# Token numbers of sorted places: matmuls of one-hot rows in place of indirect scatters

## The edit

The load that clears the list, the scatters, the load of the list and its transpose are gone. VectorE writes one-hot rows instead: for each of the row's two places, the tile number's one-hot row times the row number (`tile_hot`, in `OH0`) and the place within the tile as a one-hot row (`place_hot`, `OH1` and `OH2`). 22 accumulating matmuls (`RW`) sum their products to the table of 128 places by 29 tiles. Gathers of tiles 0 and 1 move from `END_STEPS` to the last but one step of `LAST_STEPS`, and the transposes `FW72` and `FW73` move to the step ahead of it.

```diff
-    ["low3a", "A0", "max_A0", "SC1", "FW00", "FW01"],
+    ["low3a", "A0", "max_A0", "FW00", "FW01"],
     ["B0", "max_B0", "low3b", "FW02", "FW03"],
-    ["MX0", "SC2", "FW10"],
-    ["T0a", "exp0a", "PV3", "FW11"],
-    ["T0b", "exp0b", "high0a", "FW12", "FW13"],
+    ["MX0", "OH0", "FW10"],
+    ["T0a", "exp0a", "PV3", "OH1", "FW11"],
+    ["T0b", "exp0b", "high0a", "OH2", "RW", "FW12", "FW13"],
...
-    ["MX3", "SC9", "FW71"],
-    ["T3a", "exp3a", "SC10", "FW72", "FW73"],
+    ["MX3", "FW71", "FW72", "FW73"],
+    ["T3a", "exp3a", "SG0", "SG1"],
     ["T3b", "exp3b", "high3a", "PV2", "high3b", "PL"],
...
-END_STEPS = [["low3a", "SI", "SG0", "SG1", "SG2", "SG3", "low3b", "ST0", "ST1"]] + [
+END_STEPS = [["low3a", "SG2", "SG3", "low3b", "ST0", "ST1"]] + [
...
+        def dve_hot(dve, part):
...
+            if part == 0:
+                over = [P, EARLY, SLOT_TILES]
+                numbers = tile_no[:].unsqueeze(1).to_broadcast(over)
+                dve.wait_ge(y_stored, 16 * EARLY)
+                dve.wait_ge(placed, 1)
+                step(dve.tensor_scalar(place_f[:], slot_f[:], 1.0 / P, 1.0, ALU.mult, ALU.add), 1)
+                for i in range(2):
+                    step(dve.tensor_tensor(tile_hot[:, i], place_f[:, i].unsqueeze(2).to_broadcast(over), numbers,
+                                           ALU.is_ge), 2 + 4 * i)
+                    step(dve.tensor_reduce(tiles_up[:, i], tile_hot[:, i], AXIS.X, ALU.add), 3 + 4 * i)
+                    step(dve.tensor_tensor(tile_hot[:, i], tiles_up[:, i].unsqueeze(2).to_broadcast(over), numbers,
+                                           ALU.is_equal), 4 + 4 * i)
+                    step(dve.tensor_tensor(tile_hot[:, i], tile_hot[:, i], token[:].unsqueeze(2).to_broadcast(over),
+                                           ALU.mult), 5 + 4 * i)
+                step(dve.scalar_tensor_tensor(place_f[:], tiles_up[:], -float(P), slot_f[:], ALU.mult, ALU.add), 10)
+            else:
+                over = [P, EARLY, P]
+                dve.tensor_tensor(place_hot[:, part - 1], place_f[:, part - 1].unsqueeze(2).to_broadcast(over),
+                                  place_no[:].unsqueeze(1).to_broadcast(over), ALU.is_equal).then_inc(hot_ready, 1)
...
-        def pool_scatter(pool, t):
...
-            for i in range(2):
-                pool.indirect_dma_start(ids_dram[:, :], bass.IndirectOffsetOnAxis(ap=slot_i[0:n, i, t:t + 1], axis=0),
-                                        token[0:n, t:t + 1], None).then_inc(scattered[t % 4], 16)
...
             if j == 0:
                 pool.wait_ge(y_stored, 16 * EARLY)
                 pool.wait_ge(chunk_out, its[B - 1].done("FW73"))
-                pool.wait_ge(chunk_out, its[B].done("SI"))
+                pool.wait_ge(chunk_out, its[B - 1].done("RW"))
...
-            all_scattered(sp)
-            sp.dma_start(slot_rows, ids_dram.rearrange("(j p) o -> j (p o)", p=P)).then_inc(ids_loaded, 16)
...
-            elif kind == "SI":
-                pe.wait_ge(ids_loaded, 16)
-                last = pe.transpose(f[:, 0:SLOT_TILES], slot_rows, ident[0:SLOT_TILES, 0:SLOT_TILES])
+            elif kind == "RW":
+                for i in range(2):
+                    pe.wait_ge(hot_ready, i + 1)
+                    for t in range(EARLY):
+                        rows = slice(0, tile_rows(t)[1])
+                        last = pe.matmul(f[:, 0:SLOT_TILES], place_hot[rows, i, t], tile_hot[rows, i, t],
+                                         start=i + t == 0, stop=i + t == EARLY)
```

More of the change, by code:

```diff
@@ L87 @@
 CHUNKS = ("X1T", "X2T", "SQ", "SK", "CQ", "SV", "SO", "OP", "TT", "TP")
-CHUNK_KINDS = ("CX", "CK", "CV", "SS", "SP", "MX", "PV", "BV", "FX", "FG", "FW", "FL", "FR", "ST", "SI", "GT", "BS")
+CHUNK_KINDS = ("CX", "CK", "CV", "SS", "SP", "MX", "PV", "BV", "FX", "FG", "FW", "FL", "FR", "ST", "RW", "GT", "BS")
 def is_chunk(name):
@@ L119 @@
 GATE_EXTRA = {10: ["FS10"], 11: ["FN10"], 12: ["FX10"], 13: ["FL10"], 14: ["RT00", "RE0"], 15: ["RT01"], 16: ["RT02"],
-              17: ["RT03", "RP"], 18: ["FR"], 19: ["SC0"]}
+              17: ["RT03", "RP"], 18: ["FR"]}
 LAST_STEPS = [
-    ["low3a", "A0", "max_A0", "SC1", "FW00", "FW01"],
+    ["low3a", "A0", "max_A0", "FW00", "FW01"],
     ["B0", "max_B0", "low3b", "FW02", "FW03"],
-    ["MX0", "SC2", "FW10"],
-    ["T0a", "exp0a", "PV3", "FW11"],
-    ["T0b", "exp0b", "high0a", "FW12", "FW13"],
+    ["MX0", "OH0", "FW10"],
+    ["T0a", "exp0a", "PV3", "OH1", "FW11"],
+    ["T0b", "exp0b", "high0a", "OH2", "RW", "FW12", "FW13"],
     ["A1", "max_A1", "low0a", "high0b", "FW20", "FW21"],
     ["B1", "max_B1", "low0b", "scale_heads", "FW22", "FW23"],
-    ["MX1", "SC3", "FW30", "FW31"],
-    ["T1a", "exp1a", "SC4", "TT", "FW32"],
-    ["T1b", "exp1b", "high1a", "PV0", "SC5", "FW33", "FW40"],
+    ["MX1", "FW30", "FW31"],
+    ["T1a", "exp1a", "TT", "FW32"],
+    ["T1b", "exp1b", "high1a", "PV0", "FW33", "FW40"],
     ["A2", "max_A2", "low1a", "high1b", "TP", "FW41"],
     ["B2", "max_B2", "low1b", "FW42", "FW43"],
-    ["MX2", "SC6", "FW50", "FW51"],
-    ["T2a", "exp2a", "SC7", "GZ", "FW52", "FW53"],
-    ["T2b", "exp2b", "high2a", "PV1", "SC8", "FW60", "FW61"],
+    ["MX2", "FW50", "FW51"],
+    ["T2a", "exp2a", "GZ", "FW52", "FW53"],
+    ["T2b", "exp2b", "high2a", "PV1", "FW60", "FW61"],
     ["A3", "max_A3", "low2a", "high2b", "FW62", "FW63"],
     ["B3", "max_B3", "low2b", "FW70"],
-    ["MX3", "SC9", "FW71"],
-    ["T3a", "exp3a", "SC10", "FW72", "FW73"],
+    ["MX3", "FW71", "FW72", "FW73"],
+    ["T3a", "exp3a", "SG0", "SG1"],
     ["T3b", "exp3b", "high3a", "PV2", "high3b", "PL"],
@@ L171 @@
     [f"ST{j}" for j in range(SLOT_TILES)])
-FFN_KINDS = ("FS", "FN", "FX", "FL", "FG", "FW", "FR", "RT", "RE", "RP", "PL", "SC", "SI", "SG", "ST", "SM", "BV", "GZ", "EB", "G3", "GT", "BS")
+FFN_KINDS = ("FS", "FN", "FX", "FL", "FG", "FW", "FR", "RT", "RE", "RP", "PL", "OH", "SG", "ST", "SM", "BV", "GZ", "EB", "G3", "GT", "BS", "RW")
 class Iteration:
@@ L348, in build_layer @@
         xn_dram = nc.dram_tensor("xn_scratch", (EARLY_ROWS, D), F32, kind="Internal").ap()
-        ids_dram = nc.dram_tensor("ids_scratch", (SLOTS, 1), F32, kind="Internal").ap()
         ys_dram = nc.dram_tensor("ys_scratch", (SLOTS, D), F32, kind="Internal").ap()
@@ L370, in build_layer @@
         token, row_of = sb("token", [P, EARLY]), sb("row_of", [P, SLOT_TILES], mybir.dt.int32)
-        slot_rows = y_kept[0:SLOT_TILES, 3, 0:P]
+        kept16 = y_kept[:].bitcast(F16).rearrange("p i d -> p (i d)")
+        place_hot = kept16[:, 0:2 * EARLY * P].rearrange("p (i t s) -> p i t s", i=2, t=EARLY)
+        tile_at = 2 * EARLY * P
+        tile_hot = kept16[:, tile_at:tile_at + 2 * EARLY * SLOT_TILES].rearrange("p (i t j) -> p i t j", i=2, t=EARLY)
         route_all = sb("route_all", [P, 5 * TILES * E])
@@ L381, in build_layer @@
         picked16 = sb("picked16", [P, EARLY + 1, E], F16)
-        steps, tile_no, upto = sb("steps", [P, EARLY]), sb("tile_no", [1, SLOT_TILES]), sb("upto", [P, E, E])
+        steps, tile_no, upto = sb("steps", [P, EARLY]), sb("tile_no", [P, SLOT_TILES]), sb("upto", [P, E, E])
         first_of = sb("first_of", [P, EARLY, E])
@@ L388, in build_layer @@
         slot_i = sb("slot_i", [P, 2, EARLY], mybir.dt.int32)
+        place_no = sb("place_no", [P, P])
+        tiles_up, place_f = sb("tiles_up", [P, 2, EARLY]), sb("place_f", [P, 2, EARLY])
         g_pick, g_part = sb("g_pick", [P, 2, EARLY, E]), sb("g_part", [P, 2, EARLY])
@@ L397, in build_layer @@
         y_stored = sem("y_stored")
-        ids_loaded = sem("ids_loaded")
         e_loaded = [sem(f"e_loaded{e}") for e in range(E)]
@@ L409, in build_layer @@
         place_step, experts_ready = sem("place_step"), sem("experts_ready")
-        ring_zeroed, slots_zeroed = sem("ring_zeroed"), sem("slots_zeroed")
-        scattered = [sem(f"scattered{i}") for i in range(4)]
+        hot_step, hot_ready = sem("hot_step"), sem("hot_ready")
         slots_loaded = [sem(f"slots_loaded{i}") for i in range(4)]
@@ L435, in load_y @@
             sp.wait_ge(x2_stored, 16 * ((at + n - 1) // L + 1))
-            if t == 0:
-                sp.wait_ge(slots_zeroed, 16)
             if 2 <= t < EARLY:
@@ L450, in build_layer @@
         FIRST_SUM = 3
-        PLACE_CONSTS = 9
+        PLACE_CONSTS = 10
         def store_sum(sp, t):
@@ L468, in store_slots @@
             sp.dma_start(ys_dram[j * P:(j + 1) * P], slots_out[:, j % 4]).then_inc(slots_stored[j % 4], 16)
-        def all_scattered(engine):
-            for i in range(4):
-                engine.wait_ge(scattered[i], 32 * ((EARLY - i + 3) // 4))
         def ffn_sync(sp):
@@ L628, in place_experts @@
         def place_experts(dve, step):
-            step(dve.tensor_tensor(past[:], tile_no[:].unsqueeze(2).to_broadcast([1, SLOT_TILES, E]),
-                                   tiles_end[0:1].unsqueeze(1).to_broadcast([1, SLOT_TILES, E]), ALU.is_ge))
```

(17 more changed lines are left out.)

## The program it belongs to

```python
def _L0_ffn_ref(x, gate_w, gate_b, expert_w, expert_b):
    gates = softmax(einsum('bsh,eh->bse', x, gate_w) + gate_b)
    top_gates, top_idx = lax.top_k(gates, 2)
    expert_out = einsum('bsh,eoh->bseo', x, expert_w) + expert_b
    selected = take_along_axis(expert_out, top_idx[..., None], axis=2)
    return (selected * top_gates[..., None]).sum(axis=2)

x = x + self_attention(layernorm(x))
x = x + cross_attention(layernorm(x), ctx)
x = x + _L0_ffn_ref(layernorm(x), ...)
```

## Baseline

| | |
|---|---|
| median of 3 runs | 1262.45 us (1260.8 to 1264.01) |
| span of the profiled execution (no separate time of it is recorded) | 1270.8 us |
| TensorE busy | 1184.1 us (93%) |
| VectorE busy | 837.1 us (66%) |
| ScalarE busy | 641.6 us (50%) |
| GpSimd busy | 760.8 us (60%) |
| TensorE busy, 1050.00 to 1069.00 | 11.16 of 19.00 us |
| TensorE busy, 1103.00 to 1113.00 | 7.60 of 10.00 us, granted clock 0.50 |
| TensorE busy, 1113.00 to 1124.40 | 2.52 of 11.40 us, granted clock 0.50 |
| TensorE busy, 1141.00 to 1264.00 | 123.00 of 123.00 us, granted clock 1.00 |

### One profiled run, no edit

How to read it: one execution, slowest core, us unless ns; L and a number is a source line. 1 busy time by engine, 2 the same in 40 slices (tenths; PEclk the granted TensorE clock), 3 DMA queues, 4 the chain that set the end, 5 groups by cost and what they waited for, 6 DMA issues and landing times.

```text
span 1270.8 us, 43310 instructions
## 1 busy us (share of the span) xinstructions
PE 1184.1 (93%) x19108; PEld 805.5 (63%) x19108; DVE 837.1 (66%) x1472; ACT 641.6 (50%) x942; POOL 760.8 (60%) x720
## 2 busy tenths in 40 slices
PE   4789999999999999999999999999999877679998
PEld 4456667676767676767676767576757555445554
DVE  4658686768676767777777777777777584533437
ACT  4335565656565656464746464656565544423310
POOL 1436676666667665758575757575757465453225
PEclk9799999999999999999999999999999997779999
DMA  8010101010101010110101010102020434037537
GB/s 304 2 43 2 44 8 44 10 52 17 53 17 52 17 44 17 44 42 27 49 20 51 19 52 9 45 16 61 9 64 5 131 91 78 3 107 228 171 119 232
DMA packets 39276, 76.32 MB, mean 60 GB/s; under 512 B 3906, under 2 KB 15540, under 8 KB 39092
## 3 DMA queue, kind: packets, MB, share of 16 engines
q1 hardware_dynamic: 34308, 60.20, 15.1%
q0 software_dynamic: 4784, 13.35, 3.8%
HBM read 56.90 MB, written 16.64 MB: 58 GB/s over the span
## 4 chain that ended last, share of the span: by engine, by line
PE 84%; POOL 5%; DVE 4%; issue 2%; DMA 2%; ACT 2%; another core or an unknown queue 0%; SPq 0%; POOLq 0%; ACTq 0%; DVEq 0%
PE psum L327 54%; PE psum L891 7%; PE psum L1006 7%; PE psum L991 5%; PE psum L909 2%; PE psum L868 2%; PE psum L860 1%; DMA bank<-in_L_attn_Wv 1%; PE psum L936 1%; POOL cT L692 1%; PE psum L876 1%; PE psum L824 1%; POOL w_cross_p L692 1%; DVE xT L1156 1%; POOL bank L1447 1%
## 5 line engine op out<-in xcount | busy, mean ns | idle before, releaser
L1447 POOL TENSOR_TENSOR bank<-prob,bank 128x1200 f16<-128x1200 f32 x128 | 314.8, 2470 | 199.1 <-ACT bank L1101 199.0
L1262 DVE TENSOR_REDUCE c_most<-psum 100x4 f32<-100x1444 f32 x128 | 211.5, 1653 | 14.1 <-PE psum L991 12.0
L327 PE MATMUL psum<-bank,cT 128*128 128x512 f16 (+1 forms) x864 | 198.7, 379 | 0.1
L327 PE MATMUL psum<-cT,bank 128*128 128x361 f16 x1152 | 195.3, 320 | 0.0
L1092 ACT ACTIVATE prob<-psum 128x1200 f32<-128x1200 f32 x128 | 149.8, 1171 | 79.5 <-PE psum L1006 66.9
L1101 ACT ACTIVATE bank<-prob 128x1200 f16<-128x1200 f32 x128 | 151.7, 1198 | 1.4
L327 PEld LDWEIGHTS psum<-cT,bank 128*128 128x128 f16 x1152 | 105.9, 98 | 65.0 <-DVE c_raw L1175 3.3
L1156 DVE TENSOR_TENSOR cv<-psum,cv 128x512 f16<-128x512 f32 x125 | 86.0, 688 | 87.0 <-ACT cv L1083 57.2
L327 PEld LDWEIGHTS psum<-bank,cT 128*128 128x128 f16 (+1 forms) x864 | 85.1, 101 | 88.1 <-issue 4.1
L1083 ACT ACTIVATE cv<-psum 128x512 f16<-128x512 f32 x96 | 57.3, 597 | 150.0 <-PE psum L327 148.4
L1210 DVE SCALAR_TENSOR_TENSOR bank<-psum,b_part,bank 128x361 f16<-128x361 f32 x128 | 74.4, 592 | 80.8 <-ACT bank L1069 80.8
(11 more groups left out here) (235 smaller groups left out, 1936.9 us busy)
## 6 DMA issues: line engine op xcount, KB each, us to landing
c_raw<-in_ctx SPq DMA_DIRECT2D x16, 960.0 KB
ys_scratch<-bank SPq DMA_DIRECT2D x29, 256.0 KB
bank<-in_L_ffn_expert_w SPq DMA_DIRECT2D x7, 1024.0 KB, 6.8
y_kept<-x_scratch SPq DMA_DIRECT2D x14, 256.0 KB, 3.2
x_in<-in_x SPq DMA_DIRECT2D x16, 200.0 KB
x_scratch<-x_out SPq DMA_DIRECT2D x14, 200.0 KB
xn_scratch<-y_kept SPq DMA_DIRECT2D x10, 256.0 KB, 2.8
c_raw<-in_ctx SPq DMA_DIRECT2D x16, 123.0 KB
```

The costliest lines, as they stand in the source:

```text
L327: last = pe.matmul(out_ap, a(pa), b(pb), start=(i == 0 and j == 0), stop=(i == len(pairs) - 1 and j == 2))
L1262: dve.tensor_reduce(c_most[:, hf], score[0:L, :, 0:HC], AXIS.X, ALU.max).then_inc(max_done, 1)
L1447: pool.tensor_tensor(prob16[o % 2][:, (2 + part) * PT:(3 + part) * PT], prob[:, part], prob16[o % 2][:, part * PT:(part + 1) * PT], ALU.su ...
```

## On the chip

Change in run time: -0.3%.

The changed kernel takes 1257.58 us (median of 6 runs, 1257.02 to 1258.29), the kernel before 1262.2 us (6 runs, 1260.8 to 1264.01): ratio 0.997, 95% interval 0.9958 to 0.9982, 4.6 us less. A second comparison gave 1256.95 against 1261.45 us, ratio 0.9966 (0.9955 to 0.9978).

A forecast was written before the change was run, and what follows sets the result against it. The prediction took TensorE's waits on an in-order chain in the last iteration, then on the first gathers, as the bound. Terms -1.9 - 2 - 4.4 + 3 = -5.3, with possibly larger stall gains, gave 1256.5 us, 8 in 10 between 1249 and 1262.5.

The forecast's parts named there:

- The scatters: Last iteration: removing 22 GpSimd scatters, about 28 us mostly under waits, was forecast to gain 1.9 us plus 2 us.
- The wait: Start of the last iteration: PV3 waits for a GpSimd subtraction behind two scatters; removing them was counted as 1.9 us.
- The idle stretches: TensorE stalls while scatters are in flight: 3 to 5 us return if scatters cause them, half a chance, counted 2 us.
- The handover to the expert products: Last iteration to expert products: third gather still issued behind a subtraction, first product near 1121.1, 4.4 us sooner.
- The one-hot rows: Last iteration: 7.2 us of added VectorE work, first part hidden in 5.48 us idle; 3 us exposed, moved transposes included.
- The moved weight transposes: Two groups now ahead of T3a: could expose about 2 us, counted within 3 us together with the one-hot work.

## Review

### Why the prediction was right in its sum and not in its terms

The change made the kernel 4.6 us faster (1262.2 to 1257.58 us; forecast 1256.5) because it removes work worth about 14 us of the chain and adds work and a collision worth about 12. The largest gain is the scatters themselves, 8.4 us, although nothing near them needed their data.

- **The scatters (forecast 3.9 us, in truth about 8.4).** I counted 1.9 us for a wait of TensorE (the products of the last head group, PV3, need a subtraction of GpSimd that stood behind two scatters), and half a chance of 3 to 5 us for idle stretches of TensorE beside scatters, entered as 2 us. Put back alone, with their output unread, the scatters cost 8.4 us (1261.97 against 1253.55 us for two kernels that differ in nothing else, on one chip). The wait was nearly right: with the scatters back these products start 2.65 us later after the first transpose of the maxima. The idle stretches were the term that was too small: behind that stage the same two kernels differ by another 5.7 us up to the first expert product. Three profiles of kernels with scatters have idle stretches that no visible work ends, up to 5.91 us at one place, and in each of them one inside a group of 48 matmuls that wait for nothing (1.33, 2.04 and 2.86 us); the changed kernel's profiles list none on a matmul from the picks to the last products. Their length differs from execution to execution: the stage from the second to the third transpose of the maxima took 22.06 and 16.46 us in two profiles of the kernel before, and 13.53 and 13.54 us in two of the changed kernel. That the scatters cause them is shown; by what path is not. Bandwidth it isn't: in one such stretch of 12 us the DMA queues moved 0.04 MB in 193 packets, 180 of them from the scatters. But the packets of other queues took far longer beside scatters, those that carry instructions too (3.1 in place of 1.1 us each, the rows are in the last section). That the supply of instructions is held up would fit this, and fits engines that stop between instructions that wait for nothing. It is not shown: the longest idle time inside 48 matmuls (1090.67 to 1093.53 us) begins only after such a long packet has ended (1090.29), and no run tested it.
- **The handover to the expert products (forecast 4.4 us).** I said that the first product would still wait for the third gather, which is issued behind one subtraction, and gain the load of the list, its transpose and two issues. This step is right in mechanism and near in size. From the end of that subtraction to the first product 4.8 us pass after the change, and 9.3 and 10.3 us in the two profiles of the kernel before: 4.5 to 5.5 us. The third gather to the first product took 4.7 us, forecast 4.9. With the two gathers put back alone the kernel took 1260.31 against 1256.95 us, so they bring 3.4 us; the distance was 7.8 us then, so the vanished load and transpose bring the other 1.5 to 2.5. The whole stage from the last transpose of the maxima to the first product shrank by more, from 22.21 or 23.95 to 15.50 us. The other part lies ahead of the subtraction's end, beside scatters; it is counted with the term above, and no run shows it for itself.
- **The one-hot rows (forecast 3 us together with the moved transposes).** This is a step that failed. VectorE's time was right: 0.48 or 0.49 us for each of eight operations where 0.45 was estimated, and 1.59 us for the first large one. But I let its 5.48 us of idle time hide the first part. That idle time existed because PV3 was late; with the scatters gone PV3's matmuls end at 1053.19 while VectorE is at the small operations until 1055.36. TensorE's in-order matmuls then wait 3.87 and 3.25 us for the two large ones. With this work left out the stage from the first to the second transpose of the maxima takes 14.08 in place of 20.93 us: 6.85 us exposed. One part of it is a hold-up by GpSimd: the second large operation took 3.28 us instead of 1.59.
- **The moved weight transposes.** From the last maximum's transpose to the next score matmuls 2.16 us pass, 1.20 before: about 1 us by the profiles; no run moved them alone.
- **The collision (not forecast at all).** Without scatters ahead of them GpSimd's two subtractions start while VectorE computes the places, and two products of 0.25 us take 2.20 and 2.11 us. With one wait that keeps the subtractions behind the places the kernel took 1253.55 us, and the stage from the counting of the picks to the first transpose of the maxima 9.87 in place of 13.81 us: 3.9 us of what the change could bring. The Trainium skill says on its page "SBUF — State Buffer", section "SBUF: two separate sides", that a VectorE operation with two SBUF inputs and a GpSimd operation that reads SBUF exclude each other for a whole instruction. The trace agrees: each product ends 0.1 us after a subtraction ends (subtractions until 1042.92 us, product until 1043.02), and in the other order the subtraction that began at 1056.69 in the record took 3.65 us instead of 2.47, with VectorE's one-hot operation running until 1058.02. Reductions with one input stay at their time.

Sum by the measured terms: -8.4 - 3.4 - 1.5 (or 2.5) + 6.9 + 1.0 + 3.9 = -1.5 to -2.5, against -4.6 measured. The terms come from single profiles and from two chips, and the times of the kernel before alone spread over 4.7 us. One thing outside the sum is the stage of the expert products, 1.4 to 1.7 us shorter after the change: for nearly the same matmuls TensorE was busy for 139.8 us in place of 140.9 and 141.2, at a mean granted clock of 0.99 in place of 0.98. The rest isn't settled. The forecast of 1256.5 us came out by errors that cancel: 4.5 us too little gain from the scatters and 0.5 to 1.5 from the handover, against 4.9 us too little for the added work and 3.9 for the collision.

### What to carry to other kernels

Work that is "under waits" can still be costly or useful: here scatters whose data nobody near them needed cost 8.4 us, some 3 us by standing ahead of a subtraction in GpSimd's queue and the rest beside stalls of other engines, and at the same time they kept two GpSimd operations out of VectorE's way. When an instruction is removed from an in-order queue, look at what its successors now run next to, above all a two-input VectorE operation beside a GpSimd one; a wait can then be faster than none. Idle time that ends with a late result isn't free room for new work if the same change makes that result come sooner. And profile the base twice before reading a difference of a few us from two profiles.

### What was not expected of the hardware

The DMA view of the kernel before, over one stretch with stalls (1078 to 1090):

```profile
DMA packets 193, 0.04 MB, mean 3 GB/s; under 512 B 182, under 2 KB 182, under 8 KB 192
...
q1 hardware_dynamic: 12, 0.02, 10.4%
q8 instruction: 1, 0.02, 1.7%
q0 software_dynamic: 180, 0.00, 1.2%
```

The percentages are the packets' time as a share of 16 engines over the stretch. Three loads of 48 packets in all fall into the 12 us from 1082 of the changed kernel, and the same three into the 12 us from 1084 of the kernel with the scatters put back. First without scatters, then with them:

```profile
q1 hardware_dynamic: 48, 0.05, 1.2%
q8 instruction: 2, 0.03, 1.1%
```

```profile
q1 hardware_dynamic: 48, 0.05, 14.6%
q8 instruction: 2, 0.03, 3.2%
q0 software_dynamic: 192, 0.00, 1.2%
```

- Beside indirect scatters of one 4-byte number per partition, 0.96 us each on GpSimd, TensorE and ScalarE stand idle for 0.35 to 5.91 us at a time with hardly any bytes moving (3 GB/s), and by a different amount in each execution.
- Beside them the packets of other queues take longer. The 48 packets of the loads took 14.6% of 16 times 12 us in place of 1.2%, about 0.58 us each in place of 0.05; the two packets that carry instructions took 3.2% in place of 1.1%, about 3.1 us each in place of 1.1.
- Small VectorE operations are held for a whole GpSimd operation: 88 elements took 2.20 us instead of 0.25. In the changed kernel this also hit an operation on a single partition (232 elements, 2.22 us against 0.36) beside the subtraction at the handover; there it delayed nothing that the first product waited for, since the third gather came later still.
